# An attention and FFN layer on one core: the first loads cut and reordered, and identity products on TensorE ahead of them

### What does this kernel compute?

```python
def _L0_xattn_ref(hidden_states, key_value_states, attention_mask, position_bias, ln_weight, w_q, w_k, w_v, w_out):
    x = _rmsnorm(hidden_states, ln_weight)
    h_q = (x @ w_q.T).reshape(b, lq, H, DH)
    h_k = (key_value_states @ w_k.T).reshape(b, lk, H, DH)
    h_v = (key_value_states @ w_v.T).reshape(b, lk, H, DH)
    score = jnp.einsum('bqhd,bkhd->bhqk', h_q, h_k) + position_bias[None]
    ...                                   # masked softmax
    attn = jnp.einsum('bhqk,bkhd->bqhd', score, h_v).reshape(b, lq, H * DH)
    return hidden_states + attn @ w_out.T

x = x + _L0_xattn_ref(_layernorm(x, axis=-1), ctx_4096, ...)
x = x + _L0_ffn_ref(_layernorm(x, axis=-1), ...)
```

### What does the change do?

The weights of pair 0 come in four pieces of 128 KB, each the two blocks of one column of A and one k, from an array in which each row of a piece is contiguous; they alternate with four pieces of 256 KB of context, halves of quarters B11 and B21. Pair 1 comes in two halves by k, also from that array. ScalarE and VectorE make the high and low parts piece by piece. TensorE first multiplies the identity by itself eight times into bank 7, and then runs the passes of pair 0 with both rows of A under each wait.

```diff
+WARM = 8
...
+        first_raw = kraw[:, 0].rearrange("p q k n -> p (q k n)").rearrange("p (i a n) -> p i a n", i=4, a=2)
+        second_raw = kraw[:, 1].rearrange("p q k n -> p (q k n)").rearrange("p (k a n) -> p k a n", k=2, a=4)
...
                 if w == 2:
-                    sp.wait_ge(k0_lo, 2)
-                elif 2 < w <= LAST_EARLY + 2:
-                    sp.wait_ge(k_raw_lo, w - 2)
+                    sp.wait_ge(k0_lo, 4)
+                elif w == 3:
+                    sp.wait_ge(k1_lo, 2)
+                elif w <= LAST_EARLY + 2:
+                    sp.wait_ge(k_raw_lo, w - 3)
...
+            for columns, quarter, loaded in ((0, CB11, b0_in), (1, CB21, b1_in)):
+                for k in range(2):
+                    i = 2 * columns + k
+                    sp.dma_start(first_raw[:, i], wk_plain[0].rearrange("p (i a n) -> p i a n", i=4, a=2)[:, i]).then_inc(
+                        k0_in[i], 16)
+                    sp.dma_start(c_quarter[:, quarter, k, :], ctx_t[0, columns, :, k, :]).then_inc(loaded[k], 16)
             for k in range(2):
-                sp.dma_start(kraw[:, 0, :, k, :], wqk[0][:, :, k, :]).then_inc(k0_in[k], 16)
-                sp.dma_start(c_quarter[:, CB11, k, :], ctx_t[0, 0, :, k, :]).then_inc(b0_in[k], 16)
-            sp.dma_start(c_quarter[:, CB21], ctx_t[0, 1]).then_inc(c_in[CB21], 16)
-            load_kraw(1)
+                sp.dma_start(second_raw[:, k], wk_plain[1].rearrange("p (k a n) -> p k a n", k=2, a=4)[:, k]).then_inc(
+                    k1_in[k], 16)
...
+            def plain_high(i):
+
+                columns, k = i // 2, i % 2
+                act.wait_ge(k0_in[i], 16)
+                copy(kw_hi[:, 0, BY_COLUMNS[columns], k, :], first_raw[:, i]).then_inc(k0_hi, 1)
+                if columns == 0:
+                    act.wait_ge(b0_in[k], 16)
+                    copy(c_hi[:, B11, k, :], c_quarter[:, CB11, k, :]).then_inc(b0_hi, 1)
+                else:
+                    act.wait_ge(b1_in[k], 16)
+                    copy(c_hi[:, B21, k, :], c_quarter[:, CB21, k, :]).then_inc(b1_hi, 1)
...
+            def first_passes(k, h):
+
+                high, low, t = ((b0_hi, b0_lo, B11), (b1_hi, b1_lo, B21))[k]
+                bh, bl = c_hi[:, t, h, :], c_lo[:, t, h, :]
+                rows = [(plain_bank(0, r)[:, :], kw_hi[:, 0, ((0, 3), (1, 2))[k][r], h, :],
+                         kw_lo[:, 0, ((0, 3), (1, 2))[k][r], h, :]) for r in range(2)]
+                pe.wait_ge(k0_hi, 2 * k + h + 1)
+                pe.wait_ge(high, h + 1)
+                for o, ah, al in rows:
+                    pe.matmul(o, ah, bh, start=(k == 0 and h == 0), stop=False, skip_group_check=True)
+                pe.wait_ge(k0_lo, 2 * k + h + 1)
+                for o, ah, al in rows:
+                    pe.matmul(o, al, bh, start=False, stop=False, skip_group_check=True)
+                pe.wait_ge(low, h + 1)
+                for o, ah, al in rows:
+                    m = pe.matmul(o, ah, bl, start=False, stop=(k == 1 and h == 1), skip_group_check=True)
...
+            pe.wait_ge(consts_ready, 1)
+            for i in range(WARM):
+                pe.matmul(ps[7][:, 0:P], ident[:, :], ident[:, :], start=True, stop=True)
+            for k in range(2):
+                for h in range(2):
+                    first_passes(k, h)
             for h in range(2):
-                pe.wait_ge(k0_hi, h + 1)
-                pe.wait_ge(b0_hi, h + 1)
+                pe.wait_ge(k1_lo, h + 1)
                 for row in range(2):
-                    plain_passes(0, row, 0, 0, h, (0, 3)[row], B11, 0 if row else h + 1, 0 if row else h + 1)
+                    plain_passes(1, row, 0, 0, h, (0, 3)[row], B11)
+            plain_quarter(1, 1, 0)
             pe.wait_ge(c_lo_done, 1)
-            plain_quarter(0, 1, 0)
-            pe.wait_ge(k_raw_lo, 1)
-            plain_quarter(1, 0, 0)
-            plain_quarter(1, 1, 0)
+            plain_quarter(0, 0, 1)
             pe.wait_ge(c_lo_done, 2)
-            plain_quarter(0, 0, 1)
-            pe.wait_ge(c_lo_done, 3)
             plain_quarter(0, 1, 1)
...
+    def plain(w):
+
+        first, second = pairs(w)[:2]
+        first = np.stack([first[:, (0, 3)], first[:, (1, 2)]], axis=1).transpose(0, 1, 3, 2, 4)
+        return np.stack([first.reshape(P, 8 * P), second.transpose(0, 2, 1, 3).reshape(P, 8 * P)])
```

More of the change, by code:

```diff
@@ L74, in upto, with build @@
     return n + 1 - PLAIN
-def build(nc, x, ctx_t, mask, bias, ln_w, wqk, wv, wo, f_w, f_b, f_wq, f_wk, f_a, f_bm, out):
+def build(nc, x, ctx_t, mask, bias, ln_w, wk_plain, wqk, wv, wo, f_w, f_b, f_wq, f_wk, f_a, f_bm, out):
     with ExitStack() as ctx:
@@ L203, in plain_bank @@
             return ps[4 * n + cell]
-        c_in, ln_in, mask_in = sems("c_in", 4), sem("ln_in"), sem("mask_in")
+        c_in, ln_in, mask_in = {q: sem(f"c_in{q}") for q in (CB12, CB22)}, sem("ln_in"), sem("mask_in")
         kraw_in = sems("kraw_in", 2)
@@ L216, in build @@
         c_hi_done, c_lo_done, c_summed = sem("c_hi_done"), sem("c_lo_done"), sem("c_summed")
-        k0_in, b0_in = sems("k0_in", 2), sems("b0_in", 2)
-        k0_hi, k0_lo, b0_hi, b0_lo = sem("k0_hi"), sem("k0_lo"), sem("b0_hi"), sem("b0_lo")
+        k0_in, k1_in, b0_in, b1_in = sems("k0_in", 4), sems("k1_in", 2), sems("b0_in", 2), sems("b1_in", 2)
+        k0_hi, k0_lo, k1_hi, k1_lo = sem("k0_hi"), sem("k0_lo"), sem("k1_hi"), sem("k1_lo")
+        b0_hi, b0_lo, b1_hi, b1_lo = sem("b0_hi"), sem("b0_lo"), sem("b1_hi"), sem("b1_lo")
         plain_done, plain_out = sem("plain_done"), sem("plain_out")
@@ L265, in cell_free @@
                 engine.wait_ge(scores_done, NB * (n - Q0 - 2) + cell + 1)
-        c_place = {1: 1, 2: 1, 3: 3, 6: 4, 5: 5, 7: 6, 4: 7}
+        c_place = {3: 2, 6: 3, 5: 4, 7: 5, 4: 6}
         def x_steps(n):
@@ L273, in kraw_loads @@
         def kraw_loads(w):
-            return 16 * ((w + 1) // 2 if w % 2 else w // 2)
+            return 16 * (w // 2)
+        BY_COLUMNS = (slice(0, 4, 3), slice(1, 3))
         def wide_steps(n):
@@ L313, in load_kraw @@
                     sp.wait_ge(k_summed, 4 * (w - 3))
-                sp.dma_start(kraw[:, w % 2], wqk[w]).then_inc(kraw_in[w % 2], 16)
+                sp.dma_start(kraw[:, w % 2], wqk[w - PLAIN]).then_inc(kraw_in[w % 2], 16)
             def load_vraw(m):
@@ L501, in pair_low @@
                 if raw_part:
-                    pool.wait_ge(k_raw_hi, w)
+                    pool.wait_ge(k_raw_hi, w - 1)
                     tt(lo, kraw[:, w % 2, 0:3], hi.bitcast(F32), ALU.subtract).then_inc(q_raw_lo, 1)
@@ L569, in sum_high, with second_high @@
                 copy(kw_hi[:, w % 2, 3:7], ksum[:, :]).then_inc(k_sum_hi, 1)
[L571 to L576, removed]
+            def plain_high(i):
[8 more added lines that the diff above has]
+                    copy(c_hi[:, B21, k, :], c_quarter[:, CB21, k, :]).then_inc(b1_hi, 1)
+            def second_high(k):
+                act.wait_ge(k1_in[k], 16)
+                copy(kw_hi[:, 1, 0:4, k, :], second_raw[:, k]).then_inc(k1_hi, 1)
             def plain_copy(n, cell):
@@ L642, in c21_copy @@
                 copy(stage[:, n % 2, 1], unit_bank(n, 4)[:, :]).then_inc(c21_out, 1)
[L644 to L648, removed]
+            for i in range(4):
+                plain_high(i)
+            second_high(0)
+            second_high(1)
             quarter_high(T4, CB12)
@@ L655, in _ @@
             act.wait_ge(c_summed, 4)
-            act.wait_ge(c_lo_done, 3)
+            act.wait_ge(c_lo_done, 2)
             act.wait_ge(b0_lo, 2)
+            act.wait_ge(b1_lo, 2)
             for n, cell in PLAIN_CELLS[:4]:
@@ L787, in raw_low @@
             def raw_low(w):
-                dve.wait_ge(k_raw_hi, w)
+                dve.wait_ge(k_raw_hi, w - 1)
                 sub(kw_lo[:, w % 2, 0:3], kraw[:, w % 2, 0:3], kw_hi[:, w % 2, 0:3]).then_inc(k_raw_lo, 1)
@@ L793, in sum_low, with plain_low, second_low @@
                 sub(kw_lo[:, w % 2, 3:7], ksum[:, :], kw_hi[:, w % 2, 3:7]).then_inc(k_sum_lo, 1)
[L795 to L799, removed]
+            def plain_low(i):
+                columns, k = i // 2, i % 2
+                these = BY_COLUMNS[columns]
+                dve.wait_ge(k0_hi, i + 1)
+                sub(kw_lo[:, 0, these, k, :], first_raw[:, i], kw_hi[:, 0, these, k, :]).then_inc(k0_lo, 1)
+                if columns == 0:
+                    dve.wait_ge(b0_hi, k + 1)
+                    sub(c_lo[:, B11, k, :], c_quarter[:, CB11, k, :], c_hi[:, B11, k, :]).then_inc(b0_lo, 1)
+                else:
+                    dve.wait_ge(b1_hi, k + 1)
+                    sub(c_lo[:, B21, k, :], c_quarter[:, CB21, k, :], c_hi[:, B21, k, :]).then_inc(b1_lo, 1)
+            def second_low(k):
+                dve.wait_ge(k1_hi, k + 1)
+                sub(kw_lo[:, 1, 0:4, k, :], second_raw[:, k], kw_hi[:, 1, 0:4, k, :]).then_inc(k1_lo, 1)
             def quarter_low(n, t, quarter):
@@ L883, in wide_sums @@
```

(52 more changed lines are left out.)

### What did one profiled run look like?

How to read it: one execution, slowest core, us unless ns; L and a number is a source line. 1 busy time by engine, 2 the same in 40 slices (tenths; PEclk the granted TensorE clock), 3 DMA queues, 4 the chain that set the end, 5 groups by cost and what they waited for, 6 DMA issues and landing times.

```text
span 843.1 us, 12669 instructions
## 1 busy us (share of the span) xinstructions
PE 825.9 (98%) x4236; PEld 701.1 (83%) x4236; DVE 587.2 (70%) x973; ACT 390.5 (46%) x961; POOL 261.3 (31%) x239
## 2 busy tenths in 40 slices
PE   7999999999999999899999999999999999998998
PEld 5888888888888877788888888888888888887897
DVE  6765834844757487986787677777777677787664
ACT  5643533532542555645444544554455444562221
POOL 0000000000001001875555555555555555351121
PEclk9999999999999999999999999999999999999999
DMA  8446436436555346376666666656666665740011
GB/s 305 175 135 206 171 111 214 158 143 200 162 192 168 112 153 221 125 226 204 205 201 176 188 206 200 183 183 206 203 185 181 206 179 159 257 147 1 14 38 51
DMA packets 118336, 142.28 MB, mean 169 GB/s; under 512 B 10368, under 2 KB 75008, under 8 KB 118144
## 3 DMA queue, kind: packets, MB, share of 16 engines
q1 hardware_dynamic: 118272, 141.47, 53.2%
HBM read 91.10 MB, written 50.33 MB: 168 GB/s over the span
## 4 chain that ended last, share of the span: by engine, by line
PE 95%; DVE 3%; ACT 1%; issue 1%; DMA 0%; SPq 0%; ACTq 0%
PE ps L1177 17%; PE ps L1179 17%; PE ps L1178 17%; PE ps L1309 7%; PE ps L1311 7%; PE ps L1310 7%; PE ps L1276 7%; PE ps L1261 6%; PE ps L1359 1%; PE ps L1357 1%; PE ps L1358 1%; PE ps L1198 1%; PE ps L1201 1%; PE ps L1204 1%; DVE resid L1025 1%; PE ps L1396 1%
## 5 line engine op out<-in xcount | busy, mean ns | idle before, releaser
L553 ACT ACTIVATE part<-ps 128x512 f32<-128x512 f32 x138 | 82.5, 598 | 293.8 <-PE ps L1179 293.8
L461 POOL TENSOR_TENSOR probs<-probs,row_scale 128x512 f32<-128x512 f32 x64 | 66.6, 1041 | 188.2 <-DVE row_scale L1041 188.0
L1309 PE MATMUL ps<-wo_hi,at_hi 128*128 128x512 f32 x256 | 102.4, 400 | 0.0
L709 ACT ACTIVATE probs<-probs,neg_max 128x128 f32<-128x128 f32 x256 | 99.2, 391 | 3.1 <-DVE neg_max L1013 3.1
L1311 PE MATMUL ps<-wo_hi,at_lo 128*128 128x512 f32 x256 | 100.2, 391 | 0.0
L1310 PE MATMUL ps<-wo_lo,at_hi 128*128 128x512 f32 x256 | 99.6, 389 | 0.0
L972 DVE TENSOR_TENSOR resid<-ps,resid 128x512 f32<-128x512 f32 x128 | 85.1, 685 | 20.8 <-PE ps L1311 20.6
L461 POOL TENSOR_TENSOR inv_root<-variances,minus_half 128x1 f32<-128x1 f32 (+1 forms) x10 | 8.2, 819 | 289.9 <-DVE variances L853 263.6
L1177 PE MATMUL ps<-wide_hi,kw_hi 128*128 128x512 f32 x224 | 96.7, 432 | 1.2 <-ACT part L553 0.7
L461 POOL TENSOR_TENSOR bias_mask<-room,mask_neg 128x512 f32<-128x512 f32 x64 | 74.4, 1163 | 61.5 <-DMA room<-bias 61.5
L1179 PE MATMUL ps<-wide_hi,kw_lo 128*128 128x512 f32 x224 | 87.9, 392 | 0.0
(11 more groups left out here) (127 smaller groups left out, 1706.0 us busy)
## 6 DMA issues: line engine op xcount, KB each, us to landing
k_room<-stage SPq DMA_DIRECT2D x64, 256.0 KB, 2.0
v_room<-stage SPq DMA_DIRECT2D x64, 256.0 KB, 2.4
room<-k_room SPq DMA_DIRECT2D x64, 256.0 KB, 2.8
room<-v_room SPq DMA_DIRECT2D x64, 256.0 KB, 3.7
kraw<-wqk SPq DMA_DIRECT2D x31, 512.0 KB, 3.7
turn_room<-blocks_t SPq DMA_DIRECT2D x224, 64.0 KB, 1.8
probs_t<-turn_room SPq DMA_DIRECT2D x56, 256.0 KB, 4.0
room<-wv SPq DMA_DIRECT2D x16, 512.0 KB, 6.8
```

Source lines behind the costliest of these rows:

```text
L461: return nc.gpsimd.tensor_tensor(o, a, b, op)
L553: return nc.scalar.activation(o, i, ACT.Copy)
L709: e = nc.scalar.activation(probs[:, s % 2, i, :], probs[:, s % 2, i, :], ACT.Exp, bias=neg_max[:, s % 2, i:i + 1], accum_out=row_sum[:, s ...
L1309: pe.matmul(ps_o[i][:, :], ah, wh, start=(h == 0), stop=False)
```

### How long did it take before?

| | before |
|---|---|
| time, median of 3 (range) | 847.06 us (846.82 to 847.5) |
| the profiled execution: its time, its span | 844.87 us, 843.1 us |
| TensorE busy (share of the span) | 825.9 us (98%) |
| VectorE, ScalarE, GpSimd busy | 587.2, 390.5, 261.3 us |
| chain that ended last, TensorE's share | 95% |
| TensorE waits for ScalarE's first rounded context (L1198) | 5.5 us, once |
| TensorE busy in 0 to 5, 5 to 10, 10 to 15 us | 0.00, 4.47, 5.00 us |
| granted TensorE clock in the same stretches | 1.00, 1.00, 1.00 |
| DMA in the same stretches | 152, 374, 419 GB/s |
| DMA in 0 to 8 us | 1.81 MB in 1543 packets, 1102 of them under 2 KB |

### What did the forecast say?

The prediction took TensorE, busy 98% of the span, as the bound, with arrival bounding the start: twelve matmuls at 0.227 us gain 2.7 us, a short wait takes back 0.1, so 2.6 us gained, 844.4 us, range 843.4 to 845.9.

### Did it help?

Run time stayed within half a per cent, down by 0.36%.

The changed kernel takes 843.41 us (median of 7 runs, 842.18 to 844.01) against 845.74 us for the kernel before (median of 7, 845.57 to 847.5); the ratio is 0.9964, 95% interval 0.9953 to 0.9975. That is a gain of 3.0 us (0.36% of 845.74) by the ratio, 2.1 to 4.0 us, and 2.3 us between the two medians. The profiled execution took 842.86 us with a span of 841.1 us, where the one of before took 844.87 us with 843.1 us.

The account below looks back on a forecast made before the run.

Parts of the forecast that it names:

- faster, and kept to the end: Whole kernel: the 2.6 us gained at the start stays to the end, 844.4 us; chance of faster 0.78.
- nothing behind the start would take the gain back: After the first pair: nothing should hold TensorE; the residual for product 1 of unit 3 ends 0.9 us ahead of use.
- the identity makes the pace double early: Start of TensorE: identity products run from 1.5 to 4.8 us, before the first data; pace doubles at about 7.
- 2.8 us are lost to the low clock: TensorE, 5.53 to 11.58 us: 14 intervals take 6.05 us where 0.23 each would be 3.2.
- The sum: First pair: twelve more matmuls done by about 11.0 us, 2.7 us, less a 0.1 wait for the second pair: 2.6 us.
- the term of 2.7 us: First pair: arrival bounds, its 24 matmuls end at about 11.0 us where 12 were done; twelve at 0.227 are 2.7.

Follow-up runs that it names:

- the first four experiments: Run together on one chip: changed kernel again 842.09 us, it without identity 844.62, kernel before plus identity 846.38, changed kernel with weights in the layout of before 844.17.

### Why was the prediction right in its sign and in part of its mechanism, and wrong in three steps?

**The main cause.** TensorE bounds the kernel, and the 24 matmuls of the first pair of heads ran late for two reasons at once: the first of them went at half pace, and their operands came in large pieces, the second context quarter as one of 512 KB. The change cures both, and the whole gain needs both. With the identity products alone the kernel took 846.38 us against 846.19 (ratio 1.0002); with the loads alone 844.62 us (0.9979); with both 842.09 us in the same session (0.9953; in the runs of the result it was 0.9964). Everything behind the first pair stayed as it was: in five traces at a granted clock of 1.000 the time less the start of the 25th matmul is 830.8 to 831.0 us, in both kernels and in between. The piece that mattered most among those tried is the second context quarter. In the changed kernel it was put back whole, with its rounding of 1.06 us and subtraction of 1.23 us: the ratio was 0.9995, and at equal clock 0.6 to 1.9 us of gain were left, from eight runs, where the whole change has 3.5. Cut in halves in the kernel before, together with the identity, it gave 0.9983, where the identity alone gave 1.0002.

**Right: faster, and kept to the end.** I forecast 844.4 us from 847.06, a gain of 2.6 us or 0.31%; measured were 0.36%, and 3.5 us at equal clock on one chip. The argument that nothing behind the start would take the gain back held: between the two traces the first product of the third pair moved from 30.17 to 28.22, VectorE's low part of pair 3 from 35.05 to 33.10, and the last matmul from 839.48 to 837.51.

**Right, with a small miss: the identity makes the pace double early.** I said that it runs from 1.5 to 4.8 us, ahead of the first data, and that the fast pace comes at about 7. Its row spans 1.52 to 5.30, and in the first trace it held the first matmul on data back by about 0.2 us: that one started 0.98 us behind the start of the rounding of its operand, where six of the seven other traces have 0.77 or 0.78 and one has 0.98 as well. The fast pace was there from 5.93 in that trace and from the first matmul on data, at 5.75, in the second trace of the changed kernel, but only from about 7.1 in the kernel before with the identity and the second quarter in halves. The granted clock reads 1.00 throughout; the two paces, 0.43 and 0.227 us per matmul, stand a factor of two apart, as 1.2 and 2.4 GHz do. The Trainium skill, page "TensorE: Matmul & The Clock Gate", section "Part 1: The HAM clock gate", has the array at 1.2 GHz when cold and 2.4 GHz after sustained work. The traces here agree: without the identity, matmuls starting at 4.80 kept 0.43 us until about 8.8, and 0.23 us after.

**Wrong: "2.8 us are lost to the low clock".** The prediction gave the slow pace this price. The slow matmuls hid a wait. In the kernel before, the 13th matmul had waited for the low part of the second context quarter (ready at 10.97), so doubling the pace of the twelve ahead of it could not move it. The identity alone gave 0.0 us (ratio 1.0002, interval 0.9993 to 1.0011). Its trace has waits of 1.95 and 1.02 us where the slow pace had been; part of the first belongs to a load that landed 1.3 us later than in the trace of before. The row with that release was in the same timeline; for this price I read only the distances between the matmuls. The sum did not use the 2.8 us. Its gain was twelve matmuls at 0.227 us, and that the two are nearly equal is chance.

**Wrong in size: the term of 2.7 us.** I had the 24 matmuls of the first pair end at about 11.0, bound by the arrival of the last piece, where only twelve were done before, and counted the twelve at 0.227 us. In the first trace of the changed kernel they ended at 11.90, in the second at 11.29. Not the last piece bound them: in the first trace all operands of the first pair were rounded by 9.55, and after 7.70 TensorE ran without a gap. It had waited 0.69 us for the second context half, rounded from 6.93. So the lead over the one trace of before was 1.95 and 2.56 us, and not 2.7, while the timed runs gained 3.0 us, and 3.5 at equal clock. For both to be so, the timed runs of before must start later than its trace.

**Wrong: one execution taken for the kernel.** This is the step that put the gain too low. The sum was worked out from one trace of before, which took 844.87 us where its timed runs had a median of 847.06; I subtracted from the second what I had read in the first. That trace was a lucky one: it is faster than each of the 53 timed runs of the kernel before. Among runs whose granted clock was 0.999 or more, 11 of the kernel before have a median of 845.54 us, 0.7 above it, and seven of the changed kernel have 842.18, 0.7 below its own first trace. With the 830.9 us that follow the start of the 25th matmul, these medians put it, by estimate, at about 14.6 us before and 11.3 after, where the two traces have 13.85 and 11.90. The range, 843.4 to 845.9, holds the measured 843.41 by a hair, and that is luck: the ratio on the later median of before, 0.9964 x 845.74 = 842.7 us, lies below it. The scatter of the loads belonged into the sum. That large pieces feel it more is the reading that fits. In the kernel before with the identity alone, which has the same loads as before, the second context half was rounded 1.3 us later than in the trace of before, and the 25th matmul started at 15.19, 1.3 us later too. In the changed kernel's second trace the first context half was rounded 1.0 us later than in the first, but the second 0.9 us sooner, and the 25th matmul came 0.6 us sooner. No trace of a late execution of the kernel before itself was taken, so it is not shown that this is the whole of the extra gain.

**What stays open.** How much the size and order of pair 0's weights and the layout add beside the second quarter's halves. Identity and halves gave 1.4 us of 3.0 to 4.0. With the weights read from the layout of before the kernel took 844.17 us, about 0.5 us more than the changed kernel at equal clock, but that is about the difference between the two sessions that the runs came from, and not one of its seven runs had the higher clock.

### What carries over to other kernels?

When the first matmuls are slow, look for what the matmul behind them waits for before counting the slow pace as loss. If its operand is ready only then, a faster start of TensorE is worth nothing until that operand comes sooner, and both together can be worth more than the sum of each (here 0.0 us, 1.8 us, and 4.0 us together, by the ratios of one session). Cut the first loads so that each piece, with its conversions, frees a small group of matmuls, and give every piece its own wait. For effects of a few microseconds at the start, take two or more profiles of the same kernel, and compare the profiled execution's own time with the timed median before subtracting anything from it.

### What did the runs show of the hardware?

**Loads land at different times.** In two executions of the changed kernel the first context half was rounded from 3.98 and from 4.97 us, the second from 6.93 and from 6.05, with the same program. In the first of them the first load, 128 KB, was issued from 0.74 to 1.13 and used from 3.08, 1.95 us behind its issue. The Trainium skill, page "DMA: Bandwidth & Descriptors", section "Anatomy of one DMA", gives a DMA issued from GpSimd a fixed cost of about 2.0 us, most of it the wait for the memory's receipt. The load here came from SyncE's queue and so is not the same case; its 1.95 us, transfer and all, are near that figure.

**How soon the pace doubles differs between executions.** With the identity products from 1.52 us on, the fast pace was there by 5.3 to 5.9 us in four traces (the changed kernel twice, with the layout of before, and the identity alone) and only at about 7.0 us in two (the identity with the second quarter in halves, and the second quarter whole). Without them the matmuls on data ran at 0.43 us from 5.53 to about 10.9 in the kernel before, and from 4.80 to about 8.8 with the loads of the change.

**The clock can fall late in the kernel, behind a wait.** Some executions have a mean granted clock of 0.997, some of 1.000. Windows of two of them (busy us of PE, PEld, DVE, ACT and POOL, then the granted clock, DMA share, GB/s), first the changed kernel, then the one without the identity:

```profile
758.00:760.00 2.00, 1.78 (x12) 1.68 (x13) 1.52 (x5) 0.60 (x1) 1.04 (x1) 1.00 0.00 0
760.00:762.00 2.00, 2.00 (x11) 1.63 (x10) 1.38 (x2) 0.00 (x0) 0.00 (x0) 1.00 0.00 0
```

```profile
758.00:760.00 2.00, 1.48 (x11) 1.43 (x12) 1.82 (x5) 0.32 (x1) 1.04 (x1) 0.98 0.00 0
760.00:762.00 2.00, 2.00 (x6) 1.59 (x5) 0.80 (x2) 0.28 (x1) 0.00 (x0) 0.50 0.00 0
762.00:766.00 4.00, 4.00 (x20) 3.34 (x19) 1.73 (x3) 0.60 (x1) 0.00 (x0) 0.83 0.00 0
```

In both, TensorE had waited 1.95 us for VectorE, until 758.22 and 758.52. The row of the second, in TensorE's timeline of 755 to 764 us:

```profile
758.52 1.13 PE L1327 MATMUL ps<-probs_t,room 128*128 128x128 f32 x8 [1.95 <-DVE at_lo L810]
```

In the second the granted clock then reads 0.50 from 760 to 762, the level of 1.2 GHz, and its timeline has starts 0.42 us apart from 759.95 to 763.35 instead of 0.23. From the third pair's first product to the last matmul that execution needs 810.70 us, the first 809.29: it costs 1.4 us. All three traces with a mean of 0.997 have such a fall between 756 and 768 us, and the five with 1.000 have none. A mean granted clock below 0.999 was seen in 12 of the 23 runs of the kernel before that belong to the first four experiments, in 5 of the changed kernel's 12, and in all 7 with the old layout; what decides it, no run here shows. A comparison of kernels at this size has to be made at equal clock.

**The granted clock does not tell of the slow start.** It reads 1.00 from 0 to 10 us in the kernel before, while the matmuls start 0.43 us apart, and 0.227 us apart from 11.35 on, where it reads 1.00 as well.
